# The bias of a graph layer added by GpSimd between its powers, in place of VectorE

**Trace summary.** One profiled execution on the slowest core, in us unless ns is written; L12 is line 12 of the kernel. 1 busy time (PEld: TensorE's weight loads), 2 busy tenths in 40 slices (PEclk: granted clock), 3 DMA queues, 4 the chain that ended last, 5 costly groups with the idle time before them and its releaser, 6 DMA issues.

```text
span 547.5 us, 6668 instructions
## 1 busy us (share of the span) xinstructions
PE 535.6 (98%) x2396; PEld 442.7 (81%) x2396; DVE 508.7 (93%) x550; ACT 438.9 (80%) x536; POOL 50.7 (9%) x26
## 2 busy tenths in 40 slices
PE   6999999999999999999999999999999999999995
PEld 4788888888888888888888888888888888888884
DVE  5999988898899887999999998998999999999997
ACT  6999988778776856877777777959889798889664
POOL 0000000000000000220000000220220220220353
PEclk9999999999999999999999999999999999999999
DMA  8999999999999999999999999999999999999312
GB/s 335 417 421 419 418 420 419 418 420 422 418 420 421 402 249 418 420 422 421 422 420 422 421 422 421 421 365 294 420 419 422 417 414 393 384 388 411 157 61 94
DMA packets 32961, 209.26 MB, mean 382 GB/s; under 512 B 4000, under 2 KB 4896, under 8 KB 8736
## 3 DMA queue, kind: packets, MB, share of 16 engines
q1 hardware_dynamic: 32208, 207.59, 94.2%
q10 hardware_dynamic: 720, 1.25, 0.6%
HBM read 203.57 MB, written 2.10 MB: 376 GB/s over the span
## 4 chain that ended last, share of the span: by engine, by line
PE 92%; DVE 5%; DMA 1%; issue 1%; ACT 1%; POOL 0%; POOLq 0%; DVEq 0%; ACTq 0%
PE bank L476 20%; PE bank L467 20%; PE bank L470 20%; PE bank L425 11%; PE bank L434 10%; PE bank L430 10%; DVE low L594 2%; DVE nodes L675 1%; DVE stats L649 1%; DMA nodes<-in_x_dram 1%; DVE moments L652 0%; POOL rstd L571 0%; PE bank L526 0%; ACT high L284 0%; PE bank L449 0%
## 5 line engine op out<-in xcount | busy, mean ns | idle before, releaser
L594 DVE TENSOR_TENSOR low<-raw,high 128x2048 fp32r<-128x2048 f32 (+1 forms) x264 | 441.0, 1707 | 27.6 <-ACT high L280 14.1
L284 ACT ACTIVATE high<-raw 128x2048 fp32r<-128x2048 f32 x128 | 240.9, 1910 | 41.6 <-DMA raw<-in_adj_t_dram 32.9
L280 ACT ACTIVATE high<-raw 128x512 fp32r<-128x512 f32 (+1 forms) x136 | 136.2, 1003 | 23.6 <-DMA raw<-in_adj_dram 23.4
L476 PE MATMUL bank<-low,stat_high 128*128 128x512 f32 x508 | 136.9, 391 | 0.0
L467 PE MATMUL bank<-high,stat_low 128*128 128x512 f32 x508 | 135.9, 389 | 0.0
L470 PE MATMUL bank<-high,stat_high 128*128 128x512 f32 x508 | 135.8, 389 | 0.0
L467 PEld LDWEIGHTS bank<-high,stat_low 128*128 128x128 f32 x508 | 95.3, 188 | 20.0
L470 PEld LDWEIGHTS bank<-high,stat_high 128*128 128x128 f32 x508 | 95.3, 188 | 19.9
L476 PEld LDWEIGHTS bank<-low,stat_high 128*128 128x128 f32 x508 | 94.6, 188 | 19.5 <-DVE low L594 0.4
L425 PE MATMUL bank<-high,stat_high 128*128 128x512 f32 x248 | 79.0, 393 | 5.6 <-ACT high L280 5.6
L434 PE MATMUL bank<-low,stat_high 128*128 128x512 f32 x248 | 78.9, 393 | 0.0
(11 more groups left out here) (68 smaller groups left out, 135.8 us busy)
## 6 DMA issues: line engine op xcount, KB each, us to landing
raw<-in_adj_t_dram SPq DMA_DIRECT2D x128, 1024.0 KB, 11.7
raw<-in_adj_dram SPq DMA_DIRECT2D x61, 1024.0 KB, 14.1
moved<-blocks SPq DMA_DIRECT2D x32, 96.0 KB, 5.4
nodes<-in_x_dram SPq DMA_DIRECT2D x7, 256.0 KB, 14.4
out_dram<-nodes SPq DMA_DIRECT2D x7, 256.0 KB, 2.0
raw<-in_adj_dram SPq DMA_DIRECT2D x3, 512.0 KB, 8.1
raw<-in_adj_dram SPq DMA_DIRECT2D x2, 256.0 KB, 3.7
raw<-in_adj_dram ACTq DMA_DIRECT2D x2, 256.0 KB, 5.4
```

Source lines behind the costliest of these rows:

```text
L280: act.activation(high[u % HIGHS][:, cols], raw[u % RAWS][:, cols], ACT.Copy, accum_out=row_parts[:, tile:tile + 1, h * HALF_BANKS + p])\
L284: act.activation(high[u % HIGHS][:, cols], raw[u % RAWS][:, cols], ACT.Copy)\
L476: mm = pe.matmul(psum[k][:, :], s_high[:, m, :], a_low[:, cols], start=False, stop=(g == GROUPS - 1 and m == GROUP - 1))
L594: dve.tensor_tensor(low[u % LOWS][:, cols], raw[u % RAWS][:, cols], high[u % HIGHS][:, cols].bitcast(fp32), ALU.subtract).then_inc(low_rea ...
```

**Starting point.**

- time, median of 3 runs: 549.48 us (548.41 to 550.45)
- the profiled execution's own time: 549.3 us
- its span, first to last instruction: 547.5 us
- TensorE busy: 535.6 us (98%)
- VectorE busy: 508.7 us (93%)
- ScalarE busy: 438.9 us (80%)
- GpSimd busy: 50.7 us (9%)
- granted TensorE clock, mean: 0.998

**Reference program.**

```python
def L0(x, evals, adj, t):
    x_spec = einsum('nk,nc->kc', adj, x)
    coefs = exp(-evals * clip(t[0], 1e-08, None))[:, None]
    return einsum('nk,kc->nc', adj, coefs * x_spec)

def L1(x, adj, W, b):
    d = power(adj.sum(axis=1), -0.5)          # 0 where infinite
    return (d[:, None] * adj * d[None, :]) @ x @ W.T + b

x = layernorm(x + L0(x, ...))
x = layernorm(x + L1(x, ...))
```

**Change tried.** The eight bias adds leave VectorE's program and go to GpSimd's, with the same operands and the same semaphores. GpSimd now runs: the powers of groups 0 and 1; then for each group g the bias and, for g from 1 to 6, the power of group g + 1 after it; then the powers of the last layer norm. VectorE keeps its one wait for all eight.

```diff
-            for c in range(NORMS - 1):
+            def power(c):
                 pool.wait_ge(var_ready, c + 1)
                 pool.tensor_tensor(rstd[:, c, :], var_eps[:, c, :], minus_half[:, 0:GROUP], ALU.pow)\
                     .then_inc(rstd_ready, 1)
+                pool.wait_ge(rstd_ready, c + 1)
+
+            def add_bias(g):
+                pool.wait_ge(normed, g + 1)
+                rows = nodes[:, tiles_of(g), :]
+                pool.tensor_tensor(rows, rows, bias_row[:, :].unsqueeze(1).broadcast_to([P, GROUP, C]),
+                                   ALU.add).then_inc(bias_added, 1)
+                pool.wait_ge(bias_added, g + 1)
+
+            pool.wait_ge(small_loaded, 16)
+            power(0)
+            power(1)
+            for g in range(GROUPS):
+                add_bias(g)
+                if 1 < g + 1 < GROUPS:
+                    power(g + 1)
+            for k in range(BANKS - 1):
+                power(GROUPS + k)
...
-            def add_bias(g):
-                dve.wait_ge(normed, g + 1)
-                rows = nodes[:, tiles_of(g), :]
-                dve.tensor_tensor(rows, rows, bias_row[:, :].unsqueeze(1).broadcast_to([P, GROUP, C]),
-                                  ALU.add).then_inc(bias_added, 1)
...
-                if u % BANKS == (6 if g < 3 else 5) and g < GROUPS:
-                    add_bias(h)
...
-            add_bias(GROUPS - 1)
```

**After the run.** About level: a run takes 0.45% more time than it did.

The changed kernel takes 552.31 us (median of 14 runs, 550.96 to 554.42) against 548.99 us before (median of 14, 548.09 to 551.58). The ratio is 1.0045, with a 95% interval from 1.0027 to 1.0064: 2.5 us slower, between 1.5 and 3.5 (the two medians lie 3.3 us apart, inside that interval). The forecast was 2.6 us slower.

What follows compares the result with a forecast made beforehand. The prediction took VectorE, without a wait from 397 to 538 us, to set the end, apart from what TensorE holds back. Six adds at 0.44 us more each make 2.6 us: 549.5 + 2.6 = 552.1 us, between 549.0 and 554.2.

Steps and rivals of the forecast that it cites:

- a held VectorE has no slack to give: From 397 us to 538 us VectorE never waits, so its gains or losses reach the end, apart from what TensorE holds back.
- an add holds VectorE for 1.04 us: Each GpSimd bias add after 397 us holds VectorE 1.04 us where its own add cost 0.60: 0.44 us more.
- 0.06 us for a power over 32 columns, times 16: Slowing of VectorE's splits by a GpSimd power over 32 columns, 0.06 us, scaled to 0.96 us for 512 columns.
- the lost overlap between instructions: A blocked VectorE split also loses the 0.08 us by which VectorE's instructions overlap.
- six late adds carry all of it: The six bias adds after 397 us each cost 0.44 us more, together 2.6 us.
- two early adds cost nothing: Two of the bias adds lie before 397 us, where VectorE still waits; they add nothing to the forecast.
- The other side: GpSimd's reads hold no split up; VectorE gives back up to 3.6 us, TensorE keeps most: 548.3 us; faster had 0.08.

**Why the forecast of the time held, and where its sum was wrong.**

**The main cause.** GpSimd's add reads its rows from SBUF, and while it reads, VectorE's next instruction with two SBUF inputs stands still for 0.90 us: the subtraction after a split took 1.58 us where it had taken 0.68 us. VectorE itself had spent 0.60 us on the add. The work was moved to an engine that was busy 9% of the time, and it took more of VectorE's time than when VectorE did it. A run shows that it is the reading: with GpSimd only writing, for 1.5 us at the same places of its program (and the bias left out), nothing was held, and the kernel took 1.5 us less than before instead of 2.5 us more. Another shows that the holds add up: with every add done twice the kernel took 7.8 us more than before, about six further holds. No run let GpSimd read as much without adding, so reading and calculating are told apart only by its power over 32 columns: it took 7.42 us and lengthened one split by 0.06 us.

**That the change makes the kernel slower by 2.6 us, because a held VectorE has no slack to give: right in direction and total.** It measured 2.5 us (1.5 to 3.5). The chain of work that ended last ran over TensorE for 92% of the span before, and over VectorE for 5%, mostly behind 511 us; but from 400 to 535 us neither engine waited, so VectorE had nothing to spare. In the changed kernel 24% of the chain is VectorE's, and at 500 us TensorE waits 0.71 us for VectorE's `stat_low`, which it had not done before. Behind 397 us of the execution VectorE's instructions still follow one another nearly without a gap, and a group of eight splits took 21.39 us (426.13 to 447.52) against 21.10 us before (425.12 to 446.22).

**That an add holds VectorE for 1.04 us: a little too much.** The estimate was 0.06 us for a power over 32 columns, times 16, and 0.08 us for the lost overlap between instructions. Scaling by the columns read came close, 0.96 us against 0.90 us. The overlap isn't lost: the instruction behind the held one started 1.51 us after it instead of 0.60 us. So an add that is fully held costs 0.30 us net, not 0.44.

**That six late adds carry all of it, six times 0.44 us: wrong, it is 0.9 us.** The forecast left each add where VectorE used to make it. GpSimd makes it as soon as ScalarE has normalised the group, 7 to 17 us earlier, and meets other instructions there. The add of group 2 fell into a wait of VectorE and cost nothing. The ledger behind 397 us is then three holds of 0.90 us, one of 0.92 and one of 0.52 us, and a wait of 0.32 us for ScalarE before the last hold, together 4.46 us, less six adds of 0.60 us: 0.86 us. The traces show 0.92 us (147.81 against 146.89 us from the split at 397 us to the last power), and the kernel with only these six on GpSimd was 1.2 us slower (0.2 to 2.2).

**That two early adds cost nothing, because VectorE waits there anyway: wrong by the trace.** The wait came behind the held instructions and did not swallow all of it. GpSimd added group 0 directly after the power of group 1, and so held `shift`, the small VectorE instruction that used that power (1.05 us instead of 0.15); ScalarE's next scaling waited for it, 5.49 us instead of 4.59 us, and ScalarE is what VectorE then waited for. The add of group 1 held `stat_low` by 0.90 us. Of these 1.8 us a wait of 0.46 us before the next splits took up a part, and 1.2 us were left (13.94 us from that power to the splits against 12.73 us, and 13.94 us again with only these two adds moved). VectorE's own two adds had stood in waits, so taking them away gave nothing. The chain of the changed kernel leads on from both held instructions to the split at 397.81 (start, us, what):

```profile
367.11 0.97 DVE shift L676
...
374.68 1.17 DVE stat_low L619
...
376.19 2.29 DVE low L612
...
378.49 11.78 DMA raw<-in_adj_t_dram
...
395.96 1.82 ACT high L284
...
397.81 0.04 DVE low L612
```

The late split freed its `raw` buffer late, the next load into it began late, and ScalarE, and so VectorE, waited for what was loaded. How long that took varied: from the three splits to the split at 397 us the six traces have 21.3 to 22.6 us, whatever was changed in them. The stretch gave nothing back, but its spread hides how much of the 1.2 us arrives at the end. From the first power to that split it was 55.02 us in the changed kernel and 55.96 us with only these two adds moved, against 53.51 us before and 53.64 and 54.17 us in the two other kernels without early reads. The kernel with only these two adds moved was 0.6 us slower than before, from 0.4 faster to 1.6 slower, so this share is shown by the trace and not by the time.

**The total was right by luck, because two errors offset each other:** 0.9 us behind 397 us instead of 2.6, and about 1.2 us ahead of it instead of none. Their sum, 2.1 us, lies inside the measured 1.5 to 3.5; the two traces themselves give 1.5 us ahead of 397 us (55.02 against 53.51) and 0.9 us behind it.

**The other side, that the reads slip in unheld and VectorE's freed time goes mostly to TensorE: half right.** The reads don't slip in. But the second half is what the run without reads showed: VectorE lost eight adds of 0.60 us, and the time fell by 1.5 us (0.5 to 2.6); in the late stretch 3.6 us freed became 1.0 us (145.88 us against 146.89). VectorE now waited there, four times for ScalarE for about 0.33 us and twice for TensorE (0.33 and 0.60 us), and 98% of the chain that ended last was TensorE's.

**What to carry to other kernels.**

An idle GpSimd is not free help for a VectorE that runs two-input instructions back to back: compare the time that its reading holds VectorE (here 0.90 us for 512 columns) with the time that VectorE needs itself (here 0.60 us). Work moved to another engine also moves in time, so look up what stands at the new moment: a wait swallows a hold, and an instruction that another engine is waiting for passes it on. A wait of the engine covers an earlier delay only if what it waits for does not hang on the delayed instruction.

**What the runs showed of the hardware.**

- GpSimd's add over 512 columns took 1.10 us where nothing stood in its way (a second add behind the first, at 368.80 in the kernel with two adds), and 1.31 to 2.81 us in the changed kernel, where each began during one of VectorE's two-input instructions. The Trainium skill (GPSIMD Engine Reference, "Elementwise — side-by-side cycle accounting") gives 4497 ns for 2048 columns; a quarter of that, 1.12 us, is an estimate that this row agrees with.
- A GpSimd instruction gets in between two VectorE instructions that follow one another without a gap, at the first end of an instruction after it began. The add at 417.62 began while three splits ran (411.70 to 418.39) and ended at 419.34, 0.95 us after them. It did not have to wait for a pause.
- GpSimd's memsets held nothing and were not held: four took 1.43 us beside splits. The Trainium skill (SBUF — State Buffer, "Who interferes with whom") says that a VectorE instruction with two SBUF inputs contends with a GpSimd instruction that reads SBUF and not with one that only writes; the traces agree. The Trainium skill (SBUF — State Buffer, "SBUF: two separate sides") has whichever starts first keep the shared ports for the whole instruction. These rows differ: the hold was 0.90 us of an add of 1.10 us, and a power over 4 columns that takes 1.01 us unhindered lengthened the splits beside it by nothing that can be seen (in the changed kernel 6.69 us for three splits at 411.70 without a power, and 6.69 us for the three at 426.21 beside the power at 426.44). The power over 32 columns took 7.42 us, and only one split beside it was longer, 2.34 us instead of 2.28 us. So by these rows the hold goes with the reading.
